# Two routed groups instead of three, and a rotary embedding across partition halves, in a transformer layer with routed experts

### What is the reference?

```python
x = x + attention(layernorm(x))        # 16 heads of 8, all in float32
#   q, k, v = x @ W + b;  q, k = rope(q), rope(k)
#   rope: pairs (x1, x2) -> (x1*cos - x2*sin, x1*sin + x2*cos)
#   softmax(q k^T / sqrt(8)) @ v, then @ Wo + bo
x = x + ffn(layernorm(x))
#   gates = sigmoid(xf @ Wg)           # 8 experts, the best 2 of each token
#   vals, idx = top_k(gates, 2); vals /= vals.sum(-1)
#   shared = (silu(xf @ Ws1) * (xf @ Ws3)) @ Ws2
#   routed = the same form with each chosen expert's weights, times vals
#   out = (shared + routed) / 3
```

### Which lines change?

There are two groups, of 9 and 7 batches, so 43 + 35 expert tiles instead of 31 + 31 + 23. The first group's routing is cut into pieces that stand between the maxima of iterations 11 to 14, in a buffer of its own; its first 23 scatters are issued in iterations 14 to 16. The second group is routed beside the first two shared chunks (`SH1` 2 instead of 3) and the first 16 tiles. Three instead of five chunks are combined during the tiles (`EARLY`).
The columns of Wq and Wk are reordered on the host so that the first elements of all pairs lie in partitions 0 to 63 and the second in 64 to 127. There is one projection each for q and k; ScalarE moves it to SBUF with its bias, GpSimd multiplies by the cosine, VectorE multiplies by the sine and writes the product in the other half of the partitions, and GpSimd adds.

```diff
-GB = (6, 6, 4)
+GB = (9, 7)
-SH1 = 3
-EARLY = 5
+SH1 = 2
+EARLY = 3
...
-        ROUTE_AT = {NB - 2: 0, NB - 1: 1}
+        ROUTE_AT = 12
...
                                      # GpSimd
+                if f >= 1:
+                    pool.wait_ge(lo_ok, f)
+                pool.tensor_tensor(rc[:, :, :], raw[:, :, :], rope[:, 0:1, :].broadcast_to([P, 2, S]),
+                                   op=ALU.mult).then_inc(cos_ok, 1)
+                pool.wait_ge(cos_ok, f + 1)
+                pool.wait_ge(sin_ok, 2 * f + 2)
                 pool.tensor_tensor(rc[:, :, :], rc[:, :, :], rs[:, :, :], op=ALU.add).then_inc(rot_ok, 1)
...
-                if NB - 1 <= i <= NB:
-                    if i == NB - 1:
-                        scatter_ready(0)
-                    for n in range(8) if i == NB - 1 else range(8, 12):
+                if i == NB - 2:
+                    scatter_ready(0)
+                    for n in range(0, 11):
+                        scatter(0, n)
+                if i == NB - 1:
+                    for n in range(11, 19):
+                        scatter(0, n)
+                if i == NB:
+                    for n in range(19, 23):
                         scatter(0, n)
...
                                      # ScalarE
+                def raw_evac(n, ready, done):
+                    f = i + 2
+                    act.wait_ge(ready, f + 1)
+                    if f >= 1:
+                        act.wait_ge(rot_ok, f)
+                    act.activation(raw[:, n, :], ps[:, PM + n, 0:S], ACT.Identity, bias=bcol[:, n:n + 1]).then_inc(done, 1)
...
+                    if slot == 2 and front and scores:
+                        raw_evac(0, q_ok, rq_ok)
+                    if slot == 3 and front and scores:
+                        raw_evac(1, k_ok, rk_ok)
...
                                      # VectorE
-                def rope_mul(n, wait, bank_, done):
-                    dve.scalar_tensor_tensor(rc[:, n, :], ps[:, PM + bank_, 0:S], bcol[:, 2 * n:2 * n + 1],
-                                             rope[:, 0, :], op0=ALU.add, op1=ALU.mult)
-                    dve.scalar_tensor_tensor(rs[:, n, :], ps[:, PM + bank_, S:2 * S], bcol[:, 2 * n + 1:2 * n + 2],
-                                             rope[:, 1, :], op0=ALU.add, op1=ALU.mult).then_inc(done, 1)
+                def swapped_sin(half):
+                    f, h = i + 2, P // 2
+                    dve.wait_ge(rq_ok, f + 1)
+                    dve.wait_ge(rk_ok, f + 1)
+                    if f >= 1:
+                        dve.wait_ge(rot_ok, f)
+                    there, here = slice(half * h, half * h + h), slice(h - half * h, P - half * h)
+                    dve.tensor_tensor(rs[there, :, :], raw[here, :, :], rope[here, 1:2, :].broadcast_to([h, 2, S]),
+                                      op=ALU.mult).then_inc(sin_ok, 1)
...
-                if routing is not None:
-                    route_top(routing)
...
+                if i == ROUTE_AT - 1:
+                    route_gates(0)
+                    route_best(0, 0)
+                if i == ROUTE_AT:
+                    route_weights(0)
+                if i == ROUTE_AT + 1:
+                    route_sums(0, range(2, TURNS[0]))
+                if i == ROUTE_AT + 2:
+                    route_owners(0)
                 reduce(2); reduce(3)
-                    rope_mul(0, q_ok, 0, rq_ok)
-                reduce(4)
-                    rope_mul(1, k_ok, 1, rk_ok)
-                reduce(5); reduce(6); reduce(7)
+                reduce(4); reduce(5)
+                    swapped_sin(0)
+                reduce(6)
+                    swapped_sin(1)
+                reduce(7)
+                # further pieces of the first group's routing behind reduce(7), (9), (11), (13) and (15)
...
                                      # TensorE
                 def project(n, bank_, done):
-                    for s, w in enumerate((wraw[:, 2 * n, :], wraw[:, 2 * n + 1, :])):
-                        last = mm(ps[:, PM + bank_, s * S:(s + 1) * S], w, xnT[:, :], start=True, stop=True)
-                    last.then_inc(done, 1)
+                    mm(ps[:, PM + bank_, 0:S], wraw[:, n, :], xnT[:, :], start=True, stop=True).then_inc(done, 1)
```

More of the change, by code:

```diff
@@ L30 @@
 GTX = max(GT)
+LEAD = 1 << (GTX - 1).bit_length() - 1
 SLOTS = tuple(2 * t + NE - 1 for t in GT)
@@ L68, in layer_kernel @@
         cst = sb("cst", [P, C_ALL])
-        wraw = sb("wraw", [P, 6, D])
+        wraw = sb("wraw", [P, 4, D])
         wg = sb("wg", [P, NE])
-        bcol = sb("bcol", [P, 5])
+        bcol = sb("bcol", [P, 3])
         brow = sb("brow", [P, D])
@@ L85, in layer_kernel @@
         tok = sb("tok", [P, 3 * P])
+        spare = sb("spare", [P, 4 * GTX * NE + 2 * (GTX + LEAD) * NE])
         rcs = sb("rcs", [P, 2, 2, S])
+        raw = sb("raw", [P, 2, S])
         late = sb("late", [P, 3 * S])
@@ L126, in layer_kernel, with narrow @@
         ut_flat = UT[:, :, :].rearrange("p g t -> p (g t)")
-        temps = rcs[:, :, :, :].rearrange("p c n t -> p (c n t)")
-        LEAD = NE
         def route_buffers(g):
             n, big = GT[g], GTX * NE
-            tiles_ = [temps[:, k * big:k * big + n * NE].rearrange("p (t e) -> p t e", t=n) for k in range(5)]
+            tiles_ = [spare[:, k * big:k * big + n * NE].rearrange("p (t e) -> p t e", t=n) for k in range(4)]
             size = (LEAD + GTX) * NE
-            scans = [temps[:, 5 * big + k * size:5 * big + k * size + (LEAD + n) * NE]
+            scans = [spare[:, 4 * big + k * size:4 * big + k * size + (LEAD + n) * NE]
                      .rearrange("p (t e) -> p t e", t=LEAD + n) for k in range(2)]
             return tiles_, scans
+        kept_flat = XN2[:, :, :].rearrange("p t d -> p (t d)")
         def wide(g):
-            return vx_flat[:, TT * H * 32:2 * TT * H * 32] if g < 2 else ut_flat
+            return kept_flat[:, (NT - 4) * D:(NT - 1) * D] if g == 0 else ut_flat[:, 0:3 * D]
+        def narrow(g):
+            return kept_flat[:, (NT - 1) * D:NT * D] if g == 0 else ut_flat[:, 3 * D:4 * D]
         ps = ctx.enter_context(nc.psum_tensor("ps", [P, 8, 512], F32))
@@ L231, in layer_kernel @@
         xz_v = [a.rearrange("(p j) d -> p (j d)", p=P) for a in xs]
-        ZERO_PARTS = [(g, SLOTS[g] * n // m, SLOTS[g] * (n + 1) // m) for g, m in ((0, 4), (1, 4), (2, 3)) for n in range(m)]
+        ZERO_PARTS = [(g, SLOTS[g] * n // m, SLOTS[g] * (n + 1) // m) for g, m in enumerate(-(-n // 8) for n in SLOTS) for n in range(m)]
         ZERO_AT = {1: ZERO_PARTS[0:3], 2: ZERO_PARTS[3:6], 9: ZERO_PARTS[6:9], 10: ZERO_PARTS[9:11]}
-        ROUTE_AT = {NB - 2: 0, NB - 1: 1}
-        ROUTE_BANK = (PM, SA)
+        ROUTE_AT = 12
         def tiles(b):
@@ L459, in _ @@
             run(iteration)
-            for n in range(12, 2 * GT[0]):
+            for n in range(23, 2 * GT[0]):
                 scatter(0, n)
@@ L490, in evac_heads @@
                                ACT.Copy).then_inc(ut_ok, 1)
+            act.wait_ge(bcol_ld, 16)
             norm_apply(0, X[:, tiles(0), :], xn, rstd, nbias, rs1, xn_ok)
@@ L558, in second_apply @@
                     t = i - 2
+                    if t == NB - 2:
+                        act.wait_ge(eid_ok, 1)
                     norm_apply(t, X[:, tiles(t), :], XN2[:, tiles(t), :], rstd2, nbias2, rs2, xn2_ok)
@@ L563, in iteration @@
                     first_apply()
+                if front and not scores:
+                    raw_evac(0, q_ok, rq_ok)
+                    raw_evac(1, k_ok, rk_ok)
                 for slot in range(H):
@@ L684, in step, with rows_of, route_gates @@
                 dve.wait_ge(rt, steps[0])
-            def route_top(g):
-                n, rows = GT[g], slice(GT0[g], GT0[g] + GT[g])
-                (gate, hot_0, hot_1, sel, _), (_, scan_b) = route_buffers(g)
+            def rows_of(g):
+                return slice(GT0[g], GT0[g] + GT[g])
+            def route_gates(g):
+                gate = route_buffers(g)[0][0]
                 dve.wait_ge(ge_ok, sum(GB[:g + 1]))
-                step(dve.tensor_scalar(gate, GE[:, rows, :], 1.0, None, ALU.add))
+                step(dve.tensor_scalar(gate, GE[:, rows_of(g), :], 1.0, None, ALU.add))
@@ L692, in route_top, with choice_buffers @@
                 step(dve.reciprocal(gate, gate))
-                late_first = later.broadcast_to([P, n, NE])
+            def choice_buffers(g, k):
+                n = GT[g]
+                tiles_, (_, scan_b) = route_buffers(g)
                 spot = scan_b.rearrange("p t e -> p (t e)")[:, 0:n].rearrange("p (t o) -> p t o", o=1)
[L695 to L702, removed]
+                return tiles_[0], tiles_[1 + k], later.broadcast_to([P, n, NE]), spot
@@ new lines, in route_best, with route_first_best @@
+            def route_best(g, k):
+                n = GT[g]
+                gate, hot, late_first, _ = choice_buffers(g, k)
```

(155 more changed lines are left out.)

22 lines of the change are left out of this document (9 added, 13 removed).

### What does the profiler show before the change?

How to read it: one execution, slowest core, us unless ns; L and a number is a source line. 1 busy time by engine, 2 the same in 40 slices (tenths; PEclk the granted TensorE clock), 3 DMA queues, 4 the chain that set the end, 5 groups by cost and what they waited for, 6 DMA issues and landing times. The chain is left out here.

```text
span 515.5 us, 11910 instructions
## 1 busy us (share of the span) xinstructions
PE 476.6 (92%) x3711; PEld 376.1 (73%) x3711; DVE 374.8 (73%) x919; ACT 300.4 (58%) x738; POOL 346.2 (67%) x567
## 2 busy tenths in 40 slices
PE   4589999999999999999999699598999999999994
PEld 3346777777777777777777466357999999999663
DVE  5388688888888788887888888246766568767446
ACT  2115668767776886787687468333555555555310
POOL 4695887688678767777885406777777277067771
PEclk9659999999999999999999899789999999999998
DMA  5442154323223322634232001113444455344532
GB/s 156 100 105 53 41 173 139 91 64 96 58 70 75 94 60 59 208 95 125 65 71 52 18 2 40 40 53 97 132 143 134 123 139 141 91 133 124 153 94 76
DMA packets 55917, 48.73 MB, mean 95 GB/s; under 512 B 7345, under 2 KB 50481, under 8 KB 55857
## 3 DMA queue, kind: packets, MB, share of 16 engines
q1 hardware_dynamic: 51760, 39.58, 28.4%
q0 software_dynamic: 4096, 8.40, 5.6%
HBM read 16.36 MB, written 17.43 MB: 66 GB/s over the span
## 5 line engine op out<-in xcount | busy, mean ns | idle before, releaser
L795 DVE TENSOR_REDUCE MX<-ps 128x2 f32<-128x512 f32 x256 | 169.4, 686 | 48.1 <-PE ps L1075 45.8
L513 ACT ACTIVATE PR<-ps 128x512 f32<-128x512 f32 x256 | 147.6, 601 | 65.1 <-PE ps L1093 63.5
L1075 PE MATMUL ps<-KZ,QK 96*128 96x512 f32 x256 | 119.3, 472 | 12.5 <-DVE MX L795 7.9
L1093 PE MATMUL ps<-QK,KZ 128*128 128x256 f32 x512 | 114.2, 307 | 0.5 <-ACT PR L513 0.4
L1093 PEld LDWEIGHTS ps<-QK,KZ 128*128 128x128 f32 x512 | 91.1, 191 | 29.9 <-issue 18.1
L389 POOL DMA_INDIRECT PR<-ys,SLOT x64 | 63.3, 990 | 42.8 <-DMA ys<-late 23.3
L1337 PE MATMUL ps<-tok,VX 128*128 128x128 f32 x680 | 90.0, 275 | 2.1 <-DVE VX L988 2.0
L420 POOL TENSOR_SCALAR KZ<-QK,cst 128x256 fp32r<-128x256 f32 x192 | 89.4, 488 | 0.0
L1337 PEld LDWEIGHTS ps<-tok,VX 128*128 128x128 f32 x680 | 82.6, 192 | 2.8 <-DVE VX L988 2.8
L373 POOL DMA_INDIRECT xs<-XN,SLOT x64 | 63.1, 986 | 19.5 <-issue 19.5
L1044 PE MATMUL ps<-PR,VX 128*32 128x256 f32 x1024 | 74.2, 385 | 1.3 <-ACT PR L513 0.9
(11 more groups left out here) (118 smaller groups left out, 636.6 us busy)
## 6 DMA issues: line engine op xcount, KB each, us to landing
QK<-HL SPq DMA_DIRECT2D x192, 64.0 KB, 2.0
HL<-xs SPq DMA_DIRECT2D x27, 192.0 KB
ys<-late SPq DMA_DIRECT2D x27, 192.0 KB
xs<-XF SPq DMA_DIRECT2D x8, 512.0 KB, 3.5
up_raw<-in_w_up SPq DMA_DIRECT2D x9, 256.0 KB, 2.9
out<-X SPq DMA_DIRECT2D x8, 256.0 KB, 2.9
QK<-QK SPq DMA_DIRECT2D x16, 96.0 KB, 2.2
xs<-XF SPq DMA_DIRECT2D x3, 448.0 KB, 3.9
```

Of the source, the lines that this page charges most:

```text
L513: act.activation(PR[:, h % 8, :, :], ps[:, SB + (pb + h) % 3, :].rearrange("p (a t) -> p a t", a=TT), ACT.Exp, scale=SCALE).then_inc(ex_ok, 1)
L795: dve.tensor_reduce(MX[:, qt, 2 * hp:2 * hp + 2], ps[:, SA + u % 2, :].rearrange("p (h k) -> p h k", h=2), op=ALU.max, axis=AX.X).then_inc ...
L1075: mm(ps[:, SA + u % 2, :], QK[0:KA, pa, 0, g, qt * P:(qt + 1) * P], KZ[0:KA, pa, g, j:j + 2, :], start=True, stop=True).then_inc(sa_ok, 1)
L1093: last = mm(ps[:, SB + (pb + h) % 3, kt * S:(kt + 1) * S], KZ[:, pb, g, j, kt * P:(kt + 1) * P], QK[:, pb, 0, g, :], start=True, stop=True)
```

### How long did it take before?

| | before |
|---|---|
| profiled execution | 517.29 us, span 515.5 us |
| TensorE busy | 476.6 us (92%), granted clock 0.959 |
| VectorE, ScalarE, GpSimd busy | 374.8 us (73%), 300.4 us (58%), 346.2 us (67%) |
| 200 to 220 us of the span (attention) | TensorE 19.93 us, VectorE 17.19 us, ScalarE 14.60 us, GpSimd 14.34 us |
| query and key projections, line 1100 | 35.9 us in 128 matmuls |
| indirect scatters, lines 373 (64 of them) | 63.1 us |
| indirect gathers, line 389 (64 of them) | 63.3 us |
| 280 to 290, 290 to 300 us | TensorE 7.45 us and 8.12 us of 10 |
| 320 to 340 us | TensorE 13.52 us of 20, granted clock 0.74 |

### What did the forecast say?

In the attention loop TensorE was taken as over 99% busy and GpSimd as nearly a closed loop. 517.6 - 2.5 - 10.2 + 12 - 1.6 gives about 515; with a little projection saving 513.5 us, range 503 to 523.

### Did it help?

The kernel now needs 9.3% more time.

The changed kernel took 566.27 us (median of 4, 562.2 to 568.0) against 517.75 us before (median of 4): ratio 1.0925, 95% interval 1.0863 to 1.0988. It is slower by 9%; forecast were 513.5 us, with a range of 503 to 523.

What follows compares the result with a forecast made beforehand.

Steps and rivals of the forecast that it cites:

- no projection time would be gained: Attention loop: halving the projections (35.9 us in all) saves TensorE at most about 18 us, none of it expected to arrive.
- The failed step: Longer rotary chain: GpSimd's spare time used up, ScalarE waiting longer; estimated 3 us lost over the loop, 2 us at the start.
- the 2.5 us by which the expert tiles were to start earlier: Before the expert tiles: routing stretches go, pieces overfill VectorE, one shared chunk less in front; tiles start some 2.5 us earlier.
- The stated way to slower: Attention loop: longer rotary chain stalls ScalarE, then TensorE, 0.5 us in each of 14 iterations, about 522 us; slower 0.30.
- GpSimd's pass: Attention loop: GpSimd's new cosine multiplication, 1.27 us, uses up its spare wait of about 1.26 us ahead of the rotary addition.
- The tiles: Expert tiles: 43 + 35 instead of 31 + 31 + 23, 7 fewer at 1.45 us, saving 10.2 us.
- the group switch: Between groups of expert tiles: one switch less returns 1.6 us.
- the tail: After the last tile: 28 gathers instead of 16 at 1.25 us, 15 us more, some 3 us cover before; grows about 12 us.
- the pieces of routing between the maxima: Iterations 11 to 13 of the attention loop: the pieces of routing overfill VectorE, costing about 5 us.

### Why was the prediction wrong?

The main cause of the result, worth half of the loss, is a place in ScalarE's program order. The rotated queries and keys now come through more stations: a copy to SBUF by ScalarE, two sine products on VectorE beside a cosine multiplication on GpSimd, then GpSimd's rotary addition. ScalarE's copy of the high part, which waits for that addition, stands ahead of exponentials that need nothing of it. The time from the start of the key projection to that copy went from 3.4 us to 5.8 us in most iterations and 6.8 us in the longest; ScalarE's idle time ahead of it, 9.6 us in all before, became 51.5 us; TensorE, short of emptied PSUM banks, stopped in 15 places for 18.8 us in all, up to 1.33 us each time, and then worked at the lower clock level for some microseconds (granted clock 0.93 from 60 to 230 us, 1.00 before). With this copy alone moved behind three more exponentials the changed kernel took 542.8 us instead of 566.3 us, 1.0456 instead of 1.0925 of the time before.

The other half has several parts. With GpSimd's cosine multiplication left out besides, the kernel took 529.5 us, 1.0222 of the time before. The last 2.2% were not isolated; the regrouping with the old rotary embedding loses 0.9% (523.4 us), the new rotary embedding with the old groups 7.5% (559.2 us).

Point by point:

- That no projection time would be gained was right. The projections fell from 35.9 us to 21.8 us of TensorE's time, and nothing of it arrived. The reason given, GpSimd's spare time used up by its new multiplication, was not the one that decided: without that multiplication the changed kernel still took 560.9 us.
- The failed step is the price of the longer chain: 3 us over the loop and 2 us at the start. Measured are 43.5 us over 13 steps and 5.9 us at the start. I priced the chain by GpSimd's spare wait of 1.26 us against a new pass of 1.27 us, as if a rotation that ends later cost nothing but GpSimd's own time. The chain's other reader was ScalarE, in order, already waiting 0.54 us in the iteration read, with no slack: there the idle time ahead of the copy went from 0.54 us to 3.4 us in most iterations. In the sum these 5 us had no term of their own; they could only stand in the 2.5 us by which the expert tiles were to start earlier, and the tiles start 47.6 us later (403.7 us against 356.1 us).
- The stated way to slower, ScalarE stalled by the chain and TensorE behind it, was the right mechanism with too small a size: 0.5 us in each iteration forecast. The steps grew by 3.35 us, and moving the copy took 2.03 us of that back.
- GpSimd's pass, the term that I did reckon with, was not what set the time. Left out of the changed kernel it saved 5 us (560.9 us against 566.3, the intervals of the two ratios overlap), left out of the kernel with the copy moved 13 us: it becomes a limit only when the first is gone.
- The other terms held in part. The tiles took 8.9 us less (forecast 10.2 with another 1.6 for the group switch), the tail 12.0 us more (forecast 12), and the pieces of routing between the maxima cost about 5 us as forecast (with the regrouping alone the last rotary addition comes 4.8 us later). The earlier start of the tiles did not come: with the regrouping alone they start 3.6 us later than before, so that the regrouping loses 0.9% where the sum had it gain 2.3 us. Fewer tiles were paid back by the last group's 28 gathers instead of 16, at 1.25 us each: 33.95 us from the first to the last issue, and VectorE then waits 5.95 us for the last of them.

How much of the 43.5 us is the lower clock and how much the stop itself was not separated: in the run that removed the stop the clock came back with it. An estimate comes from TensorE's busy time from 60 to 230 us, 153.97 of 170 us after and 169.14 us before. At steps of 20.76 and 17.83 us in that stretch this is 1.96 us of idle time a step instead of 0.09 us, and 18.8 us of work instead of 17.7 us although the projections take 0.9 us less ((35.9 - 21.8) / 16). So standing still and slower work cost about as much each, some 1.9 us a step. Why the third rotary addition comes 5.9 us later stays open: with the copy moved it still comes 5.6 us later.

### What carries over to other kernels?

When work is moved so that a value comes later, look up every in-order engine that waits for that value, and what stands behind the wait in its program. A first estimate of the price is the lateness less that engine's slack at this place, and not the spare time of the engine that does the work: here the copy came 2.4 us later in most iterations, ScalarE had 0.54 us of idle time there before and so no slack, and moving the copy back took 2.03 us off each step. A wait that sits in the middle of a stream of independent work, as the copy did among exponentials, is the first thing to move back: here that removed no operation and returned half of the loss. Fewer padded tiles are no gain by themselves where the last group's gathers can only start after the last tile: here 8.9 us of tiles were saved and the tail took 12.0 us more.

### What did the runs show of the hardware?

VectorE's sine product (two inputs from SBUF, 64 x 512) takes 684 to 689 ns in all 32 cases in the changed kernel without GpSimd's cosine multiplication. Beside GpSimd's multiplication, also from SBUF, it took up to 1.82 us, and ended 0.55 us after GpSimd's (210.01 + 1.28 against 210.02 + 1.82). In the other steps of the loop it began later in the multiplication (at 85.33 + 1.28, for example, against 86.42 + 0.74) and also ended about 0.55 us after it: most of it seems to run only once the other has ended. The Trainium skill, "GPSIMD Engine Reference", section 1 Specifications, says that GpSimd shares its SBUF interfaces with VectorE and names VectorE instructions with two SBUF inputs as a case of contention; the trace agrees, with 1.82 us against 0.69 us.
